# Projections of keys and queries in three rounded passes, another order around block 1's keys, and a rewritten end of the adapter

## The chip, the cores and the metric

The kernel runs on one Trainium2 chip with all 8 cores. Each core gets 8 of the 64 sequences and does the whole chain of layers for them alone; the weights are the same on every core and nothing is exchanged between cores. The metric is the device time in microseconds (us) of the slowest core.

## The reference

For x of shape (64, 64, 256) and a condition vector of 64 numbers per sequence, four layers follow one another. `t` is the condition.

```python
# L0: gated feed-forward, activations and weights quantised
h = x * ((cond @ norm_w.T + 1)[:, None] * rsqrt(mean(x*x) + 1e-6))
val, gate = split(h @ up_w.T, 2)
x = quantised(val * gelu(gate)) @ ternary(down_w).T + x
# L1: adaptive RMS norm, attention with 16 heads of 16, then SwiGLU
ada = lambda x, g, b: (t @ g.T)[:, None] * rmsnorm(x) + (t @ b.T)[:, None]
n = ada(x, attn_gamma_w, attn_beta_w)
q, k, v = n @ W_q.T, n @ W_k.T, n @ W_v.T
x = x + (t @ attn_alpha_w.T)[:, None] * (softmax(q k.T / 4) v) @ W_o.T
n = ada(x, ffn_gamma_w, ffn_beta_w)
x = x + (t @ ffn_alpha_w.T)[:, None] * (silu(n @ gate_w.T) * (n @ hidden_w.T) @ out_w.T + out_b)
# L2: layer norm with weight w and bias b, plus a bias from the condition, times w plus b again
x = (layernorm(x) * w + b + tanh(t @ lin_w.T + lin_b)[:, None]) * w + b
# L3: adapter of width 128; its two matrices are made for each sequence by a hypernetwork
down = relu(x @ (Wd + 0.1 * (t @ Wdd.T + bdd)).T + bd)
x = x + down @ (Wu + 0.1 * (t @ Wdu.T + bdu)).T + bu
```

## The kernel before, in words

A core holds 512 tokens: 4 tiles (T) of 128 tokens, that is 2 blocks (g) of 256 tokens. Each engine has its program written out by hand; the order on an engine is the order of the code, and semaphores join the engines. The stages are A (L0), B (attention), C (SwiGLU) and D (layer norm and adapter), and they overlap.

`three_pass` multiplies float32 numbers as three products of rounded halves: a number is split into `hi` (rounded by an `Identity` activation on ScalarE) and `lo` (the rest, by a subtraction on VectorE or GpSimd), and `hi*hi + hi*lo + lo*hi` is summed in PSUM. L0's up projection and all of C go this way. The projections of B use plain float32 matmuls.

The names that matter here:

- `hb[g]` is the normed and conditioned input of the attention of block g, made by two VectorE operations in `condition("B", g)`. `keys(g)`, `queries(g)`, `values(g)` are TensorE's projections of it; `keys_out`, `queries_out`, `values_out` are ScalarE's copies out of PSUM. GpSimd's `rsqrt_b(g)` gives the norm its factor.
- `score(b)`, `turn_probs(b)`, `attend(b)` are TensorE's steps for sequence b; `shift(b)` (VectorE) subtracts the row maximum, `exponent(b)` and `turned_out(b)` are ScalarE's. The loop over b has 8 rounds, block 1 is sequences 4 to 7.
- `hyper(k)`, k = 0 to 15, is the hypernetwork on one piece of 1 MB that SyncE's queue loads into a ring of 4 slots; `hyper_out(k)` copies it out.
- `quants(t)`, `quants_turn(t)`, `quants_out(t)`, `a_down(t)`, `a_residual(t)` are the last steps of stage A for tile t: round, transpose, copy, multiply, add.
- In C, `c_up(g, m)` makes one of 8 slices m of the hidden width, `silu_of` and `act_high` (ScalarE), `activate` (VectorE) and `act_low` (GpSimd) turn it into `act_hi` and `act_lo`, and `c_down(M, i)`, M = 8g + m, adds its share to tile i of the block. The last `act_lo` is made on VectorE. `c_residual`, `layer_stats` and `layer_norm` follow for each tile, `rsqrt_d` on GpSimd in between.
- In D, `d_turn(T)` transposes, `d_condition(T)` applies w squared and the condition's part, `d_down(T)`, `relu(T)`, `d_up(T)` are the adapter. The term `x` and the bias `bu` of L3 are made apart by `d_natural(T)` in the layout of the output (tokens on partitions): `xn * w2_nat + nat[N_LIN]`, on GpSimd for tiles 0 and 1 and on VectorE for tiles 2 and 3; `results_out(T)` on VectorE adds it to the adapter's result. `w2_nat` and `nat` are rows that take a way through DRAM to be spread over the partitions.
- `whole_weights(g, part, half)` (VectorE) adds the base matrix to the made ones, for two sequences at a time.

The tail of VectorE's program, as written:

```python
layer_norm(2); layer_norm(3)
d_condition(2); d_condition(3)
whole_weights(1, 1, 1)
results_out(0); results_out(1)
d_natural(2); results_out(2)
d_natural(3); results_out(3)
```

## Time and profile before

| | |
|---|---|
| median of 3 runs | 142.54 us (141.74 to 143.14) |
| profiled execution: its time, its span on the slowest core (core 0) | 142.51 us, 140.7 us |
| spans of the 8 cores | 139.1 to 140.7 us |
| busy share of the span | TensorE 91%, weight loads 66%, VectorE 63%, ScalarE 56%, GpSimd 40% |
| chain that ended last, by engine | TensorE 55%, VectorE 21%, GpSimd 8%, ScalarE 8%, issue 6% |
| mean busy share of the 16 DMA engines | nine tenths or more from about 3 to 95 us, near nothing from 116 us |

The span runs from the first to the last instruction of the slowest core. The time of an execution is 1.8 us more than that span. In the rows further down, times are in us from the start of the core's span; PE is TensorE, PEld its weight loads, DVE VectorE, ACT ScalarE, POOL GpSimd, SPq the DMA queue of SyncE.

### The profile page before, as it was taken

Reading aid. Unit: us, or ns where it says so; the run is one execution under the profiler, and the core shown is the slowest. Engines: PE = TensorE matmul, PEld = TensorE weight load, DVE = VectorE, ACT = ScalarE, POOL = GpSimd, SP = SyncE. Lnnn points to the kernel's source line nnn. Section 1 sums busy time; section 2 is a strip of 40 time slices with the busy share of each in tenths; the row PEclk is TensorE's granted clock in tenths of the full one; section 3 lists DMA queues with packets and bytes.
Section 4 is the critical chain, followed back from the end, with each engine's and each line's share of the span. In section 5 each row is a group of like instructions: output and inputs, shape, how many; then the busy total and the mean of one; then the engine's idle time right before and its main releaser. Section 6 shows DMA issues by size and latency. Waiting matters only on the chain.

```text
span 140.7 us, 2983 instructions; the slowest of 8 cores (139.1 to 140.7 us)
## 1 busy us (share of the span) xinstructions
PE 128.2 (91%) x1130; PEld 92.9 (66%) x1130; DVE 88.3 (63%) x190; ACT 78.2 (56%) x158; POOL 56.1 (40%) x83
## 2 busy tenths in 40 slices
PE   6989999999989899999996988999999999997590
PEld 2438677677556766577565556779798999986250
DVE  0068777699793157654385478651647169996793
ACT  4179665993479969975986268541443344131120
POOL 4024983000200008696369020332325668992500
PEclk9999999999999999999999999999999999999965
DMA  4999999998999999999999999997034970000013
GB/s 103 322 275 268 216 387 412 321 320 267 408 312 332 367 289 348 374 272 345 314 315 354 309 310 282 299 210 177 6 62 85 270 249 15 0 0 0 0 46 110
DMA packets 9405, 32.89 MB, mean 234 GB/s; under 512 B 1365, under 2 KB 4334, under 8 KB 6574
## 3 DMA queue, kind: packets, MB, share of 16 engines
q1 hardware_dynamic: 9072, 32.15, 73.8%
q10 hardware_dynamic: 318, 0.55, 1.0%
q8 instruction: 9, 0.15, 0.5%
q14 instruction: 6, 0.05, 0.1%
HBM read 30.04 MB, written 2.65 MB: 232 GB/s over the span
## 4 chain that ended last, share of the span: by engine, by line
PE 55%; DVE 21%; POOL 8%; ACT 8%; issue 6%; POOLq 0%; DVEq 0%
PE bank_h L1176 7%; PE bank_pair L76 4%; PE bank_h L1103 4%; PE bank_pair L1243 3%; PE bank_pair L78 3%; PE bank_pair L77 3%; PE bank_g L1291 3%; PE bank_p L1253 2%; POOL act_lo L499 2%; DVE wu L1007 2%; POOL wa_lo L443 2%; DVE prod L791 2%; PE bank_p L78 2%; PE bank_p L76 2%; PE bank_p L77 2%
## 5 line engine op out<-in xcount | busy, mean ns | idle before, releaser
L499 POOL TENSOR_TENSOR act_lo<-act_f,act_hi 128x256 fp32r<-128x256 f32 x15 | 11.9, 795 | 22.1 <-ACT act_hi L733 22.1
L1176 PE MATMUL bank_h<-ring,small 128*32 128x512 f32 x128 | 16.9, 601 | 0.0
L491 POOL TENSOR_TENSOR wc_lo<-wc_raw,wc_hi 128x1024 fp32r<-128x1024 f32 x6 | 14.1, 2363 | 5.8 <-ACT wc_hi L586 4.6
L409 POOL TENSOR_SCALAR mean_sq<-sumsq 128x2 f32<-128x2 f32 x6 | 1.2, 196 | 33.9 <-ACT xn L535 33.4
L733 ACT ACTIVATE act_hi<-act_f 128x256 fp32r<-128x256 f32 x16 | 6.7, 419 | 13.0 <-DVE act_f L989 13.0
L921 DVE TENSOR_REDUCE s_max<-bank_pair 128x8 f32<-128x512 f32 x8 | 5.5, 690 | 9.3 <-PE bank_pair L1243 9.3
L76 PE MATMUL bank_pair<-h_hi,wc_hi 128*128 128x256 f32 x32 | 9.4, 292 | 0.8 <-issue 0.8
L76 PE MATMUL bank_p<-h_hi,wc_hi 128*128 128x256 f32 x32 | 9.1, 283 | 0.0
L77 PE MATMUL bank_pair<-h_lo,wc_hi 128*128 128x256 f32 x32 | 8.9, 279 | 0.0
L78 PE MATMUL bank_pair<-h_hi,wc_lo 128*128 128x256 f32 x32 | 8.9, 278 | 0.0
L77 PE MATMUL bank_p<-h_lo,wc_hi 128*128 128x256 f32 x32 | 8.9, 278 | 0.0
L78 PE MATMUL bank_p<-h_hi,wc_lo 128*128 128x256 f32 x32 | 8.9, 277 | 0.0
L1103 PE MATMUL bank_h<-quant 128*128 128x512 bf16 x18 | 6.3, 516 | 1.2 <-DVE quant L850 1.2
L76 PEld LDWEIGHTS bank_pair<-h_hi,wc_hi 128*128 128x128 f32 x32 | 6.0, 189 | 2.0 <-issue 1.1
L1243 PEld LDWEIGHTS bank_pair<-km,q 64*128 64x128 f32 x64 | 4.2, 186 | 4.8 <-issue 2.4
L724 ACT ACTIVATE silu<-bank_pair 128x256 f32<-128x256 f32 x8 | 3.1, 384 | 7.4 <-PE bank_pair L78 7.3
L797 DVE TENSOR_REDUCE part_max<-prod 128x1 f32<-128x256 f32 x16 | 6.5, 419 | 0.5
L586 ACT ACTIVATE wc_hi<-wc_raw 128x1024 fp32r<-128x1024 f32 x6 | 6.3, 1053 | 0.6 <-ACT nat_rows L709 0.6
L578 ACT ACTIVATE hy_out<-bank_h 128x512 f32<-128x512 f32 x8 | 4.8, 594 | 3.3 <-PE bank_h L1176 3.3
L989 DVE TENSOR_TENSOR act_f<-bank_p,silu 128x256 f32<-128x256 f32 x8 | 3.4, 421 | 4.8 <-ACT silu L724 4.8
L673 ACT ACTIVATE prob<-prob 128x512 f32<-128x512 f32 x8 | 5.0, 630 | 2.4 <-DVE prob L924 2.3
L989 DVE TENSOR_TENSOR act_f<-bank_pair,silu 128x256 f32<-128x256 f32 x8 | 3.4, 422 | 4.6 <-ACT silu L724 4.5
(228 smaller groups left out, 392.8 us busy)
## 6 DMA issues: line engine op xcount, KB each, us to landing
ring<-w_hyper SPq DMA_DIRECT2D x16, 1024.0 KB, 11.7
wc_raw<-w_ffn SPq DMA_DIRECT2D x3, 1024.0 KB, 10.3
ring<-w_up SPq DMA_DIRECT2D x3, 512.0 KB, 8.4
nat<-natural_rows SPq DMA_DIRECT2D x2, 768.0 KB, 10.6
ring<-w_down SPq DMA_DIRECT2D x1, 1024.0 KB, 15.1
wb<-w_attn SPq DMA_DIRECT2D x1, 1024.0 KB, 17.9
adapter_weights<-hy_out SPq DMA_DIRECT2D x16, 64.0 KB, 7.3
adapter_weights<-hy_more SPq DMA_DIRECT2D x16, 64.0 KB, 6.3
```

Source lines behind the costliest of these rows:

```text
L76: tensor.matmul(out, s_hi, m_hi, start=start, stop=False)
L77: tensor.matmul(out, s_hi, m_lo, start=False, stop=False)
L78: return tensor.matmul(out, s_lo, m_hi, start=False, stop=stop)
L491: pool.tensor_tensor(wc_lo[:, i, cols], wc_raw[:, i, cols], wc_hi[:, i, cols].bitcast(F32), ALU.subtract).then_inc(ffn_lo_made, 1)
L499: pool.tensor_tensor(act_lo[:, m], act_f[:, m % 2], act_hi[:, m].bitcast(F32), ALU.subtract).then_inc(act_lo_made, 1)
L586: act.activation(wc_hi[:, i, cols], wc_raw[:, i, cols], ACT.Identity).then_inc(ffn_hi_made, 1)
L733: act.activation(act_hi[:, m], act_f[:, m % 2], ACT.Identity).then_inc(act_hi_made, 1)
L797: dve.tensor_reduce(part_max[:, t, q:q + 1], prod[t][:, q * QW:(q + 1) * QW], mybir.AxisListType.X, ALU.max, apply_absolute_value=True).th ...
L989: dve.tensor_tensor(act_f[:, m % 2], c_u[m % 2][:, BT:2 * BT], silu[:, m % 2], ALU.mult).then_inc(c_prod_done, 1)
L1103: pe.matmul(bank_h[:, :], quant[:, 0, 0:P], quant[:, 0, 0:512], start=True, stop=True)
L1176: ins = pe.matmul(bank_h[32 * j:32 * (j + 1), :], cond2[:, :], slot_of(HYPER_PIECE[k])[:, j * 512:(j + 1) * 512], start=True, stop=True)
L1243: ins = pe.matmul(s_ps[:, r, c * P:(c + 1) * P], q_half[g][rows, c * BS + s].rearrange("p a b -> p (a b)"), km[g][rows, :, c * BS + s], st ...
```

## The change

1. Keys and queries of both blocks go through `three_pass`. GpSimd splits the two weight matrices once into `wqk_hi` and `wqk_lo` (two copies, two subtractions), behind a wait for the weights and ahead of `rsqrt_b(0)`. For each block ScalarE's `rows_high(g)` and VectorE's `rows_low(g)` split `hb[g]`. `values` keeps float32.
2. On TensorE `hyper(3)` and `a_down(2)` stand ahead of `keys(0)`; on ScalarE `hyper_out(3)` stands ahead of `keys_out(0)`. `keys(1)` moves from the end of round 2 into round 3, and `keys_out(1)` behind `exponent(3)`.
3. The adapter's term `x + bu` is made by TensorE: ScalarE's `bias_up` adds `bu` to `x_t`, and `d_straight` multiplies it by the identity into the PSUM bank to which `d_up` then adds. Both `d_natural`, `w2_nat` and the third kind of natural rows go away, and `results_out` becomes a copy on ScalarE.
4. From M = 12 on TensorE does `c_down(·, 0)` first and `c_down(·, 1)` later. On VectorE `whole_weights(1, 1, 0)` moves behind the last `act_lo`, and `whole_weights(1, 1, 1)` between the two norms.

```diff
@@ GpSimd
                 pool.memset(v_bd[:, :, :, :, :].rearrange("p a b c d -> p (a b c d)"), 0.0).then_inc(v_zero, 1)
+                pool.wait_ge(wb_ld, 16)
+                for part in (KEY, QUERY):
+                    pool.tensor_copy(wqk_hi[:, part], wb[:, part]).then_inc(wqk_hi_made, 1)
+                for i, part in enumerate((KEY, QUERY)):
+                    pool.wait_ge(wqk_hi_made, i + 1)
+                    pool.tensor_tensor(wqk_lo[:, part], wb[:, part], wqk_hi[:, part].bitcast(F32), ALU.subtract).then_inc(wqk_lo_made, 1)
                 rsqrt_b(0)
...
-                    if m in (4, 5):
-                        d_natural(m - 4)
@@ ScalarE
+                def rows_high(g):
+                    act.wait_ge(n_h_made, g + 1)
+                    act.activation(h_hi[g][:, :, :], hb[g][:, :, :], ACT.Identity).then_inc(hb_hi_made, 1)
...
                 hyper_out(2)
+                rows_high(0)
                 quants_out(2)
...
+                hyper_out(3)
                 keys_out(0)
-                hyper_out(3)
                 quants(3)
...
                 for b in range(NB):
-                    if b == 3:
-                        keys_out(1)
...
                     exponent(b)
+                    if b == 2:
+                        rows_high(1)
+                    if b == 3:
+                        keys_out(1)
...
-                for T in range(TILES):
-                    relu(T)
+                def bias_up(T):
+                    g, i = divmod(T, 2)
+                    tok = slice(i * P, (i + 1) * P)
+                    for c in range(DC):
+                        act.wait_ge(d_xt_made, DC * T + c + 1)
+                        act.activation(x_b[:, g, c, tok], x_t[:, g, c, tok], ACT.Identity, bias=b_up[:, c:c + 1]).then_inc(d_xb_made, 1)
+
+                def results_out(T):
+                    g, i = divmod(T, 2)
+                    act.wait_ge(d_out_done, T + 1)
+                    act.activation(result[:, T], d_out[g][i][:, 0:D], ACT.Copy).then_inc(d_res_made, 1)
...
@@ VectorE
+                def rows_low(g):
+                    dve.wait_ge(hb_hi_made, g + 1)
+                    dve.tensor_tensor(h_lo[g][:, :, :], hb[g][:, :, :], h_hi[g][:, :, :].bitcast(F32), ALU.subtract).then_inc(hb_lo_made, 1)
...
                 largest(3, 3)
+                rows_low(0)
                 quantise(3)
...
                         condition("B", 1)
+                        rows_low(1)
...
@@ TensorE
                 def project(g, which):
+                    pe.wait_ge(hb_hi_made, g + 1)
+                    pe.wait_ge(hb_lo_made, g + 1)
+                    pe.wait_ge(wqk_lo_made, 2)
                     for o in range(DC):
+                        cols = slice(o * P, (o + 1) * P)
                         for c in range(DC):
-                            ins = pe.matmul(proj_bank(g, which)[:, o * BT:(o + 1) * BT], wb[:, which, c, o * P:(o + 1) * P],
-                                            hb[g][:, c], start=(c == 0), stop=(c == DC - 1))
+                            ins = three_pass(pe, proj_bank(g, which)[:, o * BT:(o + 1) * BT], (wqk_hi[:, which, c, cols], wqk_lo[:, which, c, cols]),
+                                             (h_hi[g][:, c], h_lo[g][:, c]), c == 0, c == DC - 1)
...
+                def d_straight(T):
...
+                    for c in range(DC):
+                        pe.matmul(d_out[g][i][:, c * P:(c + 1) * P], x_b[:, g, c, i * P:(i + 1) * P], ident[:, :], start=(c == 0), stop=False)
...
-                    if 3 <= M < FC or M >= FC + 3:
+                    if 3 <= M < FC or FC + 3 <= M < FC + 4:
                         c_out(M - 3)
+                    if M >= FC + 4:
+                        c_down(M - 3, 0)
```

On TensorE, at the end of stage A and the start of stage B (`bank_g` takes the keys of block 0, `bank_h` is `hyper`, the `bank_u` projection is the queries, `wd_q,q_t` is `a_down(2)`, `ident_bf,quant` is `quants_turn`), the program before reads:

```order
L1158 MATMUL bank_p<-ident_bf,quant 128x128 x7
L1196 MATMUL bank_g<-hb,wb 128x256 [waits w_rec_made,wb_ld,n_h_made]
L1196 MATMUL bank_g<-hb,wb 128x256 x3
L1176 MATMUL bank_h<-ring,small 32x512 [waits hy_made,ring_ld2]
L1176 MATMUL bank_h<-ring,small 32x512 x3
L1196 MATMUL bank_u<-hb,wb 128x256 [waits a_prod_done]
L1196 MATMUL bank_u<-hb,wb 128x256 x3
L1168 MATMUL bank_t<-wd_q,q_t 128x256 [waits a_resid_done,qt_made]
L1168 MATMUL bank_t<-wd_q,q_t 128x256 x7
```

and now, the keys' first products at the end:

```order
L1190 MATMUL bank_h<-ring,small 32x512 x3
L1182 MATMUL bank_t<-wd_q,q_t 128x256 [waits a_resid_done,qt_made]
L1182 MATMUL bank_t<-wd_q,q_t 128x256 x7
L76 MATMUL bank_g<-h_hi,wqk_hi 128x256 [waits b_hb_hi_made,b_hb_lo_made,w_rec_made,b_wqk_lo_made,wb_ld,n_h_made]
L77 MATMUL bank_g<-h_lo,wqk_hi 128x256
```

The keys stand two steps later, and `a_down(2)`, which waits for ScalarE's `quants_out(2)` (`qt_made`), stands ahead of them.

On VectorE, from the last `activate` to the norm of tile 2, the program before reads:

```order
L1007 TENSOR_TENSOR wu<-wu,base 128x512 [waits wu_ld1]
L989 TENSOR_TENSOR act_f<-bank_p,silu 128x256 [waits c_act_lo_made,c_act_hi_made,c_silu_done]
L1082 TENSOR_TENSOR act_lo<-act_f,act_hi 128x256 [waits c_act_hi_made]
L997 TENSOR_TENSOR y_t<-bank_pair,nat 128x256 [waits c_y_done]
L1000 TENSOR_TENSOR X<-X,y_t 128x256 [waits c_bias_made,c_scaled]
```

and now:

```order
L1020 TENSOR_TENSOR act_f<-bank_p,silu 128x256 [waits c_act_lo_made,c_act_hi_made,c_silu_done]
L1101 TENSOR_TENSOR act_lo<-act_f,act_hi 128x256 [waits c_act_hi_made]
L1038 TENSOR_TENSOR wu<-wu,base 128x512 [waits wu_ld1]
L1028 TENSOR_TENSOR y_t<-bank_pair,nat 128x256 [waits c_y_done]
L1031 TENSOR_TENSOR X<-X,y_t 128x256 [waits c_bias_made,c_scaled]
```

The addition to `wu` now stands in the place where VectorE waits for `c_y_done`.

On TensorE, the end of the program for tiles 2 and 3 reads before:

```order
L1384 MATMUL bank_g<-x_t,wd 64x64 [waits d_relu_done,wd_made,d_xt_made]
L1384 MATMUL bank_g<-x_t,wd 64x64 x7
L1400 MATMUL bank_p<-wu,down 64x256 [waits wu_made,d_relu_done]
L1400 MATMUL bank_p<-wu,down 64x256
L1400 MATMUL bank_pair<-wu,down 64x256 [waits c_scaled,wu_made,d_relu_done]
L1400 MATMUL bank_pair<-wu,down 64x256
```

and now:

```order
L1402 MATMUL bank_g<-x_t,wd 64x64 [waits d_relu_done,wd_made,d_xt_made]
L1402 MATMUL bank_g<-x_t,wd 64x64 x7
L1416 MATMUL bank_p<-ident,x_b 128x128 [waits d_xb_made]
L1416 MATMUL bank_p<-ident,x_b 128x128
L1425 MATMUL bank_p<-wu,down 64x256 [waits wu_made,d_relu_done]
L1425 MATMUL bank_p<-wu,down 64x256
L1416 MATMUL bank_pair<-ident,x_b 128x128 [waits c_scaled,d_xb_made]
L1416 MATMUL bank_pair<-ident,x_b 128x128
L1425 MATMUL bank_pair<-wu,down 64x256 [waits wu_made,d_relu_done]
L1425 MATMUL bank_pair<-wu,down 64x256
```

Two float32 matmuls by the identity stand ahead of each tile's last product.

## Rows read from the trace of the kernel before

**Rows 1.** Timeline, ScalarE, 39 to 50 us: start, us, engine line op tiles

```profile
41.85 1.02 ACT L573 ACTIVATE q_t<-bank_p 128x1024 bf16<-128x1024 bf16 x1 [0.23 <-PE bank_p L1158]
...
44.30 1.25 ACT L660 ACTIVATE km<-bank_g,small 128x512 f32<-128x512 f32 x2
...
45.91 1.16 ACT L568 ACTIVATE quant<-prod,minus_half 128x1024 bf16<-128x1024 f32 x1
46.95 1.27 ACT L654 ACTIVATE q<-bank_u,small 128x512 f32<-128x512 f32 x2
```

**Rows 2.** Timeline, TensorE, 41 to 49 us

```profile
41.65 1.95 PE L1196 MATMUL bank_g<-hb,wb 128*128 128x256 f32 x8
...
46.35 1.04 PE L1168 MATMUL bank_t<-wd_q,q_t 128*128 128x256 bf16 x8
...
48.28 0.71 PE L1243 MATMUL bank_pair<-km,q 64*128 64x128 f32 x8 [0.44 <-ACT q L654]
```

**Rows 3.** Timeline, TensorE, second and last of 24 passes of c_up(0, 0)

```profile
86.80 0.28 PE L77 MATMUL bank_pair<-h_lo,wc_hi 128*128 128x256 f32 x1
...
89.39 0.28 PE L78 MATMUL bank_p<-h_hi,wc_lo 128*128 128x256 f32 x1
```

**Rows 4.** Timeline, VectorE and TensorE, 57 to 65 us and 85 us

```profile
57.91 0.69 DVE L842 TENSOR_TENSOR hb<-hb,CT 128x512 f32<-128x512 f32 x1
...
58.66 1.99 PE L1196 MATMUL bank_u<-hb,wb 128*128 128x256 f32 x8 [0.35 <-DVE hb L842]
...
60.58 0.72 PE L1243 MATMUL bank_pair<-km,q 64*128 64x128 f32 x8
...
61.34 0.69 DVE L921 TENSOR_REDUCE s_max<-bank_pair 128x8 f32<-128x512 f32 x1 [2.74 <-PE bank_pair L1243]
...
62.41 1.99 PE L1196 MATMUL bank_g<-hb,wb 128*128 128x256 f32 x8
...
64.34 1.97 PE L1227 MATMUL bank_u<-wb,hb 128*64 128x128 f32 x32
...
85.81 0.69 DVE L847 TENSOR_TENSOR h_lo<-h,h_hi 128x512 fp32r<-128x512 f32 x1 [0.70 <-ACT h_hi L590]
```

**Rows 5.** Timeline, VectorE and GpSimd, 117 to 123 us

```profile
117.56 1.28 DVE L1007 TENSOR_TENSOR wd<-wd,base 128x512 f32<-128x512 f32 x2
...
120.34 2.37 DVE L1007 TENSOR_TENSOR wu<-wu,base 128x512 f32<-128x512 f32 x2
...
120.99 1.18 POOL L503 TENSOR_TENSOR result<-xn,w_nat 128x256 f32<-128x256 f32 x1
```

**Rows 6.** Timeline, the end: VectorE, TensorE, ScalarE, 128 to 139 us

```profile
128.99 0.42 DVE L997 TENSOR_TENSOR y_t<-bank_pair,nat 128x256 f32<-128x256 f32 x1 [0.78 <-PE bank_pair L78]
...
130.39 0.65 PE L1400 MATMUL bank_u<-wu,down 128*64 128x256 f32 x4
...
133.35 0.60 DVE L1027 SCALAR_TENSOR_TENSOR x_t<-bank_t,l_w,CT 128x128 f32<-128x128 f32 x2
...
134.01 0.69 PE L1384 MATMUL bank_h<-x_t,wd 128*64 128x64 f32 x16
...
134.74 0.37 ACT L739 ACTIVATE down<-bank_h,small 128x128 f32<-128x128 f32 x1 [3.93 <-PE bank_h L1384]
...
138.06 0.42 DVE L1044 TENSOR_TENSOR result<-bank_pair,result 128x256 f32<-128x256 f32 x1
```

**Rows 7.** Timeline and DMA view of core 1: load of the attention weights, GpSimd

```profile
13.53 0.47 SPq L354 DMA_DIRECT2D wb<-w_attn  x1
...
wb<-w_attn SPq DMA_DIRECT2D x1, 1024.0 KB, 19.7
...
38.35 0.19 POOL L409 TENSOR_SCALAR mean_sq<-sumsq 128x2 f32<-128x2 f32 x1 [13.36 <-ACT xn L535]
```

**Rows 8.** The page's costliest groups: GpSimd's subtractions | busy, mean ns | idle

```profile
L491 POOL TENSOR_TENSOR wc_lo<-wc_raw,wc_hi 128x1024 fp32r<-128x1024 f32 x6 | 14.1, 2363 | 5.8 <-ACT wc_hi L586 4.6
```

**Rows 9.** Windows of core 0: us, busy us of PE, PEld, DVE, ACT, POOL, granted TensorE clock

```profile
135.00:136.00 1.00, 1.00 (x16) 0.58 (x13) 1.00 (x4) 0.48 (x2) 0.00 (x0) 0.53 0.00 0
```

107 lines of the change are left out of this document (54 added, 53 removed).

## The prediction

> **What bounds the kernel now.** I read the chain of waits first, then each engine's timeline where the change touches it. The table of the profile gives TensorE 55% of the chain and VectorE 21%; there is no one engine to relieve, so each stretch has to be read by itself. Three stretches are touched. From 41 to 49 us ScalarE sets the pace: between the copy of the transposed quants at 41.85 and the end of the queries' copy at 48.2 it has no idle time but the 0.23 us ahead of it, and score(0) starts at 48.28 behind it [rows 1, 2]. From there to the end of the attention TensorE works nearly without a gap, except where block 1's conditioned rows are late (0.35 us ahead of keys(1)) [rows 4]. From 115 to 139 us VectorE sets the pace: it makes the activations, the whole adapter weights, the norms and the results, and its last result starts at 138.06, ends at 138.48, and 2.2 us of storing are left to the span's 140.7 [rows 6]. The DMA engines are nearly full to 95 us, but the chain shows no wait for them in the touched stretches, and the change takes bytes away.
>
> **Three passes in place of float32.** A projection of one block is 8 float32 passes at 0.24 us: the busy 1.95 us are 1.92 from start to start, as keys(1) at 58.66 and score(3) at 60.58 show [rows 2, 4]. In c_up the same shape, 128x256 in rounded halves, starts a pass every (89.39 - 86.80) / 22 = 0.118 us [rows 3]. Twelve of them are 1.41 us. So each of the four projections gets 0.51 us shorter on TensorE. What they need first is paid by others: GpSimd's split of the weights, and for each block one ScalarE and one VectorE step. From the conditioned row's end to the start of the subtraction is 0.70 us, and the subtraction itself 0.69, the row at 85.81 [rows 4].
>
> **Block 0.** ScalarE was free at 41.62 (41.85 less the 0.23 idle) [rows 1]. Now rows_high(0) takes its place for about 0.6, so quants_out(2) starts at 42.2 and ends at 43.25. TensorE has done hyper(3) by then and waits for that copy: a_down(2) goes from 43.25 to 44.2 (1.04 busy, 0.1 of it beside the next step) [rows 2]. keys(0) then takes 1.41, to 45.6, its result is seen at 45.75. rows_low(0) is done by 42.9, ahead of that, and costs nothing but 0.7 on a rounding that ScalarE wants only at 47. From the keys' copy to the queries' copy ScalarE took 46.95 - 44.30 = 2.65, with hyper_out(3), some 0.45 (1.61 to the quants' row, less 1.15 for the copy), in it; that one now lies ahead, in ScalarE's own gap, so 2.2: the queries' copy starts at 47.95. score(0) came 1.33 behind it [rows 1, 2], so 49.3. **Cost: 1.0 us.** The projections' shorter time is lost here because the keys stand behind a ScalarE copy.
>
> **Block 1.** All runs 1.0 later up to the conditioned rows: 58.60 becomes 59.6 [rows 4]. hb_hi takes it to 60.3, hb_lo to 61.0, or to 61.5 if GpSimd slows it. GpSimd starts its first subtraction of C's weights (2.36 us each) on the same semaphore [rows 8], and the pair of additions to wu took 2.37 beside GpSimd against 1.28 for the pair at 117.56, so 1.19 against 0.64 each [rows 5]. Here the two do overlap; I take 1.1. TensorE no longer stands idle: it was ready at 58.31, and does score(3), the transposes and attend(1), 62.41 - 60.58 = 1.83, in the meantime: ready for keys(1) at 61.15 [rows 4]. The next limit is not TensorE. shift(3) stands behind rows_low(1) on VectorE (two steps of 0.7), then exponent(3), 0.6 like half of the two-step copies, then the keys' copy (1.25) [rows 1, 4]; only then values(1) may write. That is 64.3 to 64.8, against 64.34 before [rows 4]. TensorE's own work, keys and queries at 2.8, ends at 64.0 to 64.3 and waits a little. **Front in all: 0 to +0.5; I take +0.3**, as the contended row is the nearer one. So of 2.0 us of TensorE work that are saved, and 0.35 of wait, nothing arrives at values(1). Behind it the order is as before, and the shift stays as it is to the end of C.
>
> The row at 120.34 shows VectorE slowed beside GpSimd. The Trainium skill, "GPSIMD Engine Reference", section "Key points", says that the two share their SBUF interfaces and contend when a VectorE instruction has two SBUF inputs. rows_low is such an instruction, so the rule speaks against this part of the change; by the rule the front costs +0.4, without contention nothing.
>
> **GpSimd's split of the weights.** No row shows a copy of 128x512 on GpSimd. Its cost lies between nothing and that of the two-input subtraction, 2.36 / 2 = 1.18 [rows 8]; I take 0.8. Two copies and two subtractions are then 4.0 us, at most 4.7. On core 1, where the weights land last, that is from 13.53 + 19.7 = 33.2 to 37.2 or 37.9, and rsqrt_b(0) behind it in the queue is wanted at 38.35 [rows 7]. So it is hidden on every core, by 0.4 us in the worst case, and block 0's rows have another 1.3 us (42.9 against 44.2) ahead of the keys.
>
> **The last slices of C.** GpSimd's four d_natural steps (one is the 1.18 us row) go away. Beside them VectorE's additions to wu took 2.37; half of that stretch still lies beside act_lo, so I expect 1.5 to 1.8 [rows 5]. The next pair should gain some 0.4 in the same way. GpSimd's act_lo(14) no longer stands behind a d_natural. And one addition (0.6) leaves the place ahead of the last activate. In sum the last act_lo is ready some 1.5 us earlier. With tile 0's products first, c_y of tile 2 is done at 127.2, against 128.95; the y_t behind it moves from 128.99 to 127.3 [rows 6]. The nine remaining products of c_down at 3 x 0.118 = 0.35 keep TensorE busy to 128.55. Tile 3's residual follows directly on VectorE, and its norm is ready at 131.5.
>
> **The end.** TensorE is the next to be late. From 128.55 it has d_down(0), d_down(1) (0.55 each, 0.69 busy with the end of the last pass), and twice d_straight and d_up. d_up is 0.5 (0.65 busy) [rows 6]. d_straight has no row: two float32 matmuls of 128 columns are four passes at half of 0.24, so 0.48; it can't be below 0.24 (two passes, as if it were a transposition) nor above 0.96 (as 256 columns). Sum 3.0, so d_turn(2) runs at 131.55 and d_condition(2) starts at 131.95, against 133.35: **-1.4** [rows 6]. From there, before, it took 5.13 to the end of the last result (133.35 to 138.48), because six VectorE steps and an addition to wu stand in a row. Now: x_t(2) 0.6, x_t(3) 0.6; d_down(2) from 132.55, relu(2) 0.73 behind its start (134.01 to 134.74) at 133.3 [rows 6]; bias_up(3), two ScalarE steps of some 0.3; relu(3) at 134.15; on TensorE d_straight(2), d_up(2), d_straight(3), d_up(3) from 133.65 to 135.6; ScalarE's copy of tile 3 from 135.8 to 136.2. That is 4.25: **-0.9**. With 0.24 or 0.96 for d_straight it would be -1.3 or 0. The tail in all: -2.3, from -1.2 to -2.8.
>
> **Sum.** The profiled execution: 140.7 of span and 1.8 around it, 142.5, which is the median of the runs shown. 142.5 + 0.3 - 2.3 = **140.5 us**.
>
> **Rivals.**
> 1. The front pays back: rows_low(1) is not slowed and GpSimd's contention falls wholly away in C. Then 0 and -2.8: 139.7 us. For it: the wu additions are the dearest of their line. Against: GpSimd's subtraction and rows_low(1) are released by the same semaphore, 0.7 us apart.
> 2. The activations stay the limit: VectorE's additions still meet act_lo in every pair, the last act_lo comes only 0.6 earlier, and the norms of tiles 2 and 3 wait for it. The tail is then -0.6 and -0.7, in all 141.5 us. For it: the pair of 2.37 began before the first d_natural did [rows 5].
> 3. TensorE at half clock at the end. On core 0 the granted clock was 0.53 from 135 to 136 us [rows 9], between the 2.4 and 1.2 GHz levels, behind a stretch in which TensorE waited for the norms; no one waited for it then, as VectorE was later. Now the end of the path is TensorE's. If the clock falls only for the last two d_up and d_straight, it costs 1.0: 141.5 us. **The slower case**: it falls from d_turn(2) on. The path from 131.5 to 135.6 is some 4.0 us of TensorE work or waits on it; at half clock that is +3.5 to +4.0, in all 144.3 us. It decides as soon as the granted clock is 0.5 before 132 us. Against it: with the waits for the norms gone, TensorE is busier from 125 us on than before.
> 4. GpSimd's split ends late. If the copies are as dear as subtractions and all four are slowed by VectorE by half, 7 us, they end on core 1 at 40.2, 1.9 late; of that 1.3 is cover: +0.6, 141.1 us.
> 5. The change does less than it says: ScalarE's added work (bias_up, the copies) is as late as VectorE's was. ScalarE was idle for 3.93 us ahead of relu(2) [rows 6], so this is unlikely: 142.3 us.
>
> **How the numbers follow.** The forecast (139.9 to 141.1) 0.48, rival 1 0.14, rival 2 0.14, rival 3 with its small price 0.07 and as the slower case 0.06, rival 4 0.05, rival 5 0.06. The measurement tells 1% (1.4 us) from no change at best. Faster by over 1%, that is under 141.1: the forecast, rival 1 and a part of rival 4, 0.64. Slower by over 1%: 0.06, and 0.01 for the rest. The range of 139.2 to 142.3 leaves out the slower case and the edge of rivals 1 and 5.
>
> **What would show it.** In the profile after: twelve passes at 0.118 in each projection; score(0) some 1.0 us later and values(1) within 0.4 of before; a wait of keys(0) that ends with ScalarE's copy of quants; rows_low(1) near 1.1 us; the pair of additions to wu under 1.9; c_y of tile 2 some 1.5 us earlier; four passes for each d_straight; the last result on ScalarE about 2.3 us earlier against the front's shift. The prediction is wrong if score(0) is not later, if another engine than ScalarE ends the wait of the keys, or if the last stretch on TensorE is at half clock.

## The result

The changed kernel takes **144.08 us** (median of six runs, 143.19 to 144.34), the kernel before 142.20 (six runs, 141.74 to 143.14). The ratio is **1.011, 95% interval 1.008 to 1.015**: 1.9 us slower, where 140.5 was forecast, and outside the range. A few executions that lie well above the others of their kernel (two of the five of e9, one to two of the ten of e1, e3, e12, e13 and e15) are left out of the ratios below, but not out of the medians and of the counts of fallen clocks.

The slowest core is one whose clock fell. From the list of cores of the changed kernel, with their spans and their mean granted TensorE clock:

```profile
core 0: 140.0 us, clock 1.000
...
core 2: 141.4 us, clock 0.988
core 3: 140.3 us, clock 1.000
...
core 7: 139.4 us, clock 1.000
```

In each of the six runs the slowest core, in one of them level with a core at 1.000, is one whose mean clock is 0.988. The 16 cores of that kind in the six runs have a median span of 141.6 us, the 32 others one of 140.2. A table by stretch shows what 0.988 stands for: us, busy us of each engine with the number of instructions, granted clock, DMA share, GB/s. Core 2 first:

```profile
46.00:50.00 4.00, 2.51 (x29) 2.01 (x27) 0.00 (x0) 4.00 (x6) 0.00 (x0) 1.00 1.00 373
50.00:54.00 4.00, 4.00 (x39) 3.59 (x38) 1.38 (x2) 1.67 (x5) 0.00 (x0) 0.57 1.02 307
```

Core 3, which did not fall:

```profile
50.00:54.00 4.00, 4.00 (x56) 2.90 (x54) 1.96 (x4) 2.81 (x7) 0.00 (x0) 1.00 1.05 330
```

For some 3.4 us ((1 - 0.57) x 4 / 0.5) core 2's TensorE is at its lower level of 1.2 GHz, right behind a stretch in which it was busy for 2.51 of 4 us. Core 3 was busy for the same 2.51 us there and did not fall, so it doesn't hit every core. On core 2 it hits the values' projection. Its timeline on TensorE (start, us, line, output and inputs; in brackets the idle time ahead and what ended it), to be held against [rows 2, 4]:

```profile
41.37 0.62 PE L1172 MATMUL bank_p<-ident_bf,quant 128*128 128x128 bf16 x8 [0.47 <-ACT quant L564]
...
43.28 1.05 PE L1182 MATMUL bank_t<-wd_q,q_t 128*128 128x256 bf16 x8 [0.28 <-ACT q_t L569]
...
48.16 0.62 PE L1172 MATMUL bank_p<-ident_bf,quant 128*128 128x128 bf16 x8 [0.96 <-ACT quant L564]
49.32 0.71 PE L1261 MATMUL bank_pair<-km,q 64*128 64x128 f32 x8 [0.53 <-ACT q L655]
49.96 3.53 PE L1245 MATMUL bank_g<-wb,hb 128*64 128x128 f32 x32
...
64.52 0.36 PE L76 MATMUL bank_u<-h_hi,wqk_hi 128*128 128x256 f32 x1 [1.71 <-DVE h_lo L872]
```

The values' projection took 1.97 us before and takes 3.53 here. And keys(1), which waited 0.35 us before [rows 4], waits 1.71 for VectorE's rows_low(1). That is this row of VectorE, between two of GpSimd:

```profile
61.34 2.37 POOL L495 TENSOR_TENSOR wc_lo<-wc_raw,wc_hi 128x1024 fp32r<-128x1024 f32 x1 [2.00 <-DVE hb L867]
...
61.96 2.31 DVE L872 TENSOR_TENSOR h_lo<-hb,h_hi 128x512 fp32r<-128x512 f32 x1 [0.70 <-ACT h_hi L586]
...
63.68 2.83 POOL L495 TENSOR_TENSOR wc_lo<-wc_raw,wc_hi 128x1024 fp32r<-128x1024 f32 x1
```

VectorE's subtraction ends at 64.27, 0.56 us behind the end of GpSimd's first one (63.71). The second one of GpSimd, which starts meanwhile, takes 2.83 us; the ones that meet no such operation take 2.37.

To see the rest without the clock, I take core 7 of both kernels; its clock fell in neither, and the two started alike (quants_turn(2) at 41.14 and 41.05). Core 0, whose rows stand ahead of the prediction, isn't used here: it lost 1.08 us at 74.9 in a stall of TensorE's issue that no other core of that run had. Before, on core 7 (values(1), last act_lo, x_t(2), last result):

```profile
64.28 1.97 PE L1227 MATMUL bank_u<-wb,hb 128*64 128x128 f32 x32
126.22 0.43 DVE L1082 TENSOR_TENSOR act_lo<-act_f,act_hi 128x256 fp32r<-128x256 f32 x1 [0.48 <-ACT act_hi L733]
131.76 0.60 DVE L1027 SCALAR_TENSOR_TENSOR x_t<-bank_t,l_w,CT 128x128 f32<-128x128 f32 x2
136.47 0.42 DVE L1044 TENSOR_TENSOR result<-bank_pair,result 128x256 f32<-128x256 f32 x1
```

After, on core 7, with TensorE's steps of the end, which answer to [rows 6]:

```profile
65.60 1.64 PE L1245 MATMUL bank_u<-wb,hb 128*64 128x128 f32 x26
125.62 0.43 DVE L1101 TENSOR_TENSOR act_lo<-act_f,act_hi 128x256 fp32r<-128x256 f32 x1 [0.48 <-ACT act_hi L736]
128.51 0.69 PE L1402 MATMUL bank_h<-x_t,wd 128*64 128x64 f32 x16
...
129.59 0.71 PE L1416 MATMUL bank_u<-ident,x_b 128*128 128x128 f32 x4
130.11 0.38 DVE L1051 TENSOR_SCALAR xn<-X,moments,rstd 128x256 f32<-128x256 f32 x1
130.24 0.65 PE L1425 MATMUL bank_u<-wu,down 128*64 128x256 f32 x4
130.82 0.71 PE L1416 MATMUL bank_pair<-ident,x_b 128*128 128x128 f32 x4
...
132.04 0.44 PE L1383 MATMUL bank_t<-ident,xn 128*128 128x128 f32 x2
132.52 0.61 DVE L1060 SCALAR_TENSOR_TENSOR x_t<-bank_t,l_w,CT 128x128 f32<-128x128 f32 x2 [0.57 <-PE bank_t L1383]
133.19 0.69 PE L1402 MATMUL bank_h<-x_t,wd 128*64 128x64 f32 x16 [0.48 <-DVE x_t L1060]
...
136.88 0.38 ACT L764 ACTIVATE result<-bank_pair 128x256 f32<-128x256 f32 x1 [0.84 <-PE bank_pair L1425]
```

VectorE's pair of additions to wu, core 2, which answers to [rows 5]:

```profile
122.09 1.82 DVE L1038 TENSOR_TENSOR wu<-wu,base 128x512 f32<-128x512 f32 x2
```

Core 7's stretches, the first one counted from its quants_turn(2):

| stretch, core 7 | before | after | difference | forecast |
|---|---|---|---|---|
| to values(1) | 23.14 | 24.55 | +1.41 | +0.3 |
| values(1) to last act_lo | 61.94 | 60.02 | -1.92 | -1.5 |
| last act_lo to x_t(2) | 5.54 | 6.90 | +1.36 | +0.1 |
| x_t(2) to the end of the last result | 5.13 | 4.74 | -0.39 | -0.9 |

Sum +0.46. A core at half clock adds 1.56 (3.53 - 1.97), and 142.20 + 0.46 + 1.56 = 144.2, against 144.08 measured. So there are three things to test: the front's 1.41, the clock, and the end's -0.95 in place of -2.3.

### The profile page after: what moved, and what is told of

It is laid out like the page before. It is cut to its first block, busy times and chain, and to the rows that moved or that the text cites. A ratio compares the mean times of both kernels' runs of the same rounds, so it can differ in the third digit from the quotient of the medians.

```text
span 141.4 us, 3055 instructions; the slowest of 8 cores (139.4 to 141.4 us)
## 1 busy us (share of the span) xinstructions
PE 130.2 (92%) x1162; PEld 96.0 (68%) x1162; DVE 86.8 (61%) x184; ACT 83.0 (59%) x172; POOL 56.2 (40%) x79
## 4 chain that ended last, share of the span: by engine, by line
PE 63%; DVE 13%; ACT 11%; issue 6%; POOL 6%; DVEq 0%; ACTq 0%; POOLq 0%
PE bank_h L1190 7%; PE bank_pair L76 4%; PE bank_h L1117 4%; PE bank_pair L78 3%; PE bank_pair L77 3%; PE bank_pair L1261 3%; PE bank_g L1309 3%; PE bank_g L1245 2%; PE bank_o L76 2%; ACT quant L564 2%; PE bank_u L76 2%; PE bank_p L1271 2%; PE bank_o L78 2%; PE bank_o L77 2%; POOL wa_lo L445 2%
## 5 line engine op out<-in xcount | busy, mean ns | idle before, releaser
L495 POOL TENSOR_TENSOR wc_lo<-wc_raw,wc_hi 128x1024 fp32r<-128x1024 f32 x6 | 14.6, 2450 | 6.5 <-ACT wc_hi L582 4.5
L76 PEld LDWEIGHTS bank_p<-h_hi,wc_hi 128*128 128x128 f32 x32 | 6.0, 189 | 0.3 <-DVE act_f L1020 0.3
L538 ACT ACTIVATE wa_hi<-ring 128x512 fp32r<-128x512 f32 x8 | 4.7, 620 | 2.7 <-DMA ring<-w_up 2.7
```

Of the source, the lines that this page charges most:

```text
L76: tensor.matmul(out, s_hi, m_hi, start=start, stop=False)
L495: pool.tensor_tensor(wc_lo[:, i, cols], wc_raw[:, i, cols], wc_hi[:, i, cols].bitcast(F32), ALU.subtract).then_inc(ffn_lo_made, 1)
```

## The experiments

Each set ran on one chip, with its own runs of the kernel before; ratios are against those. "Fell" counts runs in which some core had a mean clock of 0.98 to 0.99; the set of e5 to e8 had a clock of its own, as told at e8. The mean doesn't tell where a core fell. The traces show four places: 50 to 54 us and 63 to 67 us, behind the waits of the changed front; 11 to 15 us on one core each of e3, e4 and e16, ahead of the stretches that the change touches; and 132 to 139 us in kernels with the end of before (before itself, e2, e18), where the last result came at most 0.2 us later for it. So a count of 1 in 10 can be the third place, and those of e2 and e18 hold the fourth.

| kernel | median us | before there | ratio, 95% interval | fell |
|---|---|---|---|---|
| e1_tail | 141.13 | 142.07 | 0.991 (0.988 to 0.995) | 0 of 10 |
| e2_front | 144.78 | 142.07 | 1.019 (1.015 to 1.023) | 4 of 4, the end in it |
| e3_late_split | 142.43 | 142.07 | 0.999 (0.996 to 1.002) | 7 of 10 |
| e4_keys_first | 143.70 | 142.07 | 1.013 (1.008 to 1.017) | 4 of 4 |
| e5_no_straight | 141.00 | 143.58 | 0.984 (0.979 to 0.989) | - |
| e6_order_before | 142.63 | 143.58 | 0.994 (0.993 to 0.996) | - |
| e7_fill | 144.94 | 143.58 | 1.009 (1.007 to 1.012) | - |
| e8_front_mended | 142.34 | 143.58 | 0.992 (0.989 to 0.995) | - |
| e9_changed_again | 144.49 | 142.65 | 1.016 (1.014 to 1.019) | 5 of 5 |
| e10_fill_again | 142.71 | 142.65 | 1.004 (1.000 to 1.008) | 1 of 10 |
| e11_turn_early | 141.09 | 142.65 | 0.990 (0.986 to 0.995) | 1 of 10 |
| e12_mended | 141.16 | 142.65 | 0.991 (0.988 to 0.994) | 1 of 10 |
| e13_fill_keys_only | 143.58 | 142.13 | 1.008 (1.004 to 1.011) | 7 of 10 |
| e14_wait_alone | 149.65 | 142.13 | - | see there |
| e15_tail_again | 141.18 | 142.13 | 0.993 (0.990 to 0.996) | 1 of 10 |
| e16_no_straight_again | 139.79 | 142.13 | 0.982 (0.977 to 0.988) | 1 of 4, at 11 us |
| e17_wait_score | 142.37 | 142.14 | 1.000 (0.997 to 1.003) | 0 of 10 |
| e18_front_mended_alone | 141.60 | 142.14 | 0.998 (0.994 to 1.002) | 10 of 10, in the trace at the end alone |

### The two halves

**e1_tail**: the kernel before with the hunks of the end alone.

```diff
                 d_down(1)
+                d_straight(0)
                 d_up(0)
...
                     for c in range(DC):
                             ins = pe.matmul(proj_bank(g, which)[:, o * BT:(o + 1) * BT], wb[:, which, c, o * P:(o + 1) * P],
```

> The kernel before with the changed end alone: natural rows cut to two, x_b and d_straight, results by ScalarE, tile 0's products first, no d_natural on GpSimd. Projections, their order and the rest of the front stay in float32 as before. Theory: on the cores of the changed kernel whose clock never fell, C and the end together gave back 0.9 us (from values(1) to the end of the last result), so here 142.2 - 0.9 = 141.3 us, ratio 0.994; the last act_lo comes 1.9 us earlier against values(1), and 1.3 of that are lost until x_t(2), because TensorE is late. Rival: the end gains nothing by itself, and what looks like a gain is the front's lateness being absorbed further on (transfers had more time): then 142.2 or more, ratio 1.00 to 1.005.

**e2_front**: the hunks of the front alone.

```diff
+                hyper(3)
+                a_down(2)
                 keys(0)
-                hyper(3)
                 queries(0)
-                a_down(2)
...
                 d_down(1)
                 d_up(0)
```

> The kernel before with the changed front alone: three-pass projections, GpSimd's split of the weights, rows_high, rows_low, and the new order around keys(0) and keys(1). The end is that of before. Theory: score(0) +0.9 and values(1) +1.4 in all, passed on unchanged to the end: 143.6 us, and on most runs one core with a clock at half for about 3.5 us behind score(0), which adds up to 1.5: 144.4 to 145.1, ratio 1.015 to 1.02. Rival: the front's lateness is absorbed in C, since VectorE or the weights are the limit there: under 142.9, ratio 1.00 to 1.005.

Both theories held: 0.991 (repeated: 0.993) and 1.019. The end gains about 1 us, the front loses 2.7, and the halves add up to the whole (+1.8 us against +1.9 and, in e9, +1.8). No core fell in e1_tail; in the trace of e2_front cores 3 and 7 did, from 63.6 us on, behind the wait of keys(1).

### GpSimd beside rows_low(1)

**e3_late_split**

```diff
-                pool.wait_ge(n_h_made, BLOCKS)
+                pool.wait_ge(hb_lo_made, BLOCKS)
                 for i in range(3):
```

> The changed kernel; GpSimd's first subtraction of C's weights waits for rows_low(1) (VectorE's h_lo of block 1) instead of the conditioned rows, so the two don't overlap. Theory: rows_low(1) falls from 2.31 to 0.69 us, keys(1) starts 1.6 us earlier, values(1) 1.3 to 1.6 earlier, and that arrives at the end: 144.1 - 1.5 = 142.6 us, ratio 1.003 to before. Rival a: the 2.31 is not GpSimd's doing (the rows beside ScalarE's copy, or the DMA's writes), h_lo stays above 2: 144.1, ratio 1.013. Rival b: h_lo is short but shift(3) right behind it is slowed in its place, values(1) gains under 0.5: 143.7.

The same VectorE row, core 1 of e3_late_split:

```profile
60.61 0.69 DVE L872 TENSOR_TENSOR h_lo<-hb,h_hi 128x512 fp32r<-128x512 f32 x1 [0.70 <-ACT h_hi L586]
...
64.59 0.66 PE L1245 MATMUL bank_u<-wb,hb 128*64 128x128 f32 x8
```

2.31 us became 0.69, and values(1) comes 22.95 us behind quants_turn(2) on this core, against 24.55: 1.6 earlier. The theory held to the row and in the time (142.43). The runs split by the clock: three without a fall had a median of 141.09, five with one 142.51, and two more with one took 143.51 and 143.86. **A fall costs a run 1.4 us**, by the first eight. In the trace the one core that fell in the touched stretch did so at 50.7 us, behind the wait ahead of score(0), which this kernel still has.

### The order around keys(0)

**e4_keys_first**

```diff
                 hyper(3)
-                a_down(2)
                 keys(0)
                 queries(0)
+                a_down(2)
 # ScalarE:
+                keys_out(0)
                 hyper_out(3)
-                keys_out(0)
```

> The changed kernel with block 0's order nearly as before: TensorE does hyper(3), keys(0), queries(0), a_down(2) (the down projection last), ScalarE copies the keys ahead of hyper_out(3). Three passes and all else stay. Theory: keys(0) starts at 43.2 instead of 44.2, score(0) 0.9 earlier, TensorE's waits of 0.96 and 0.54 us ahead of score(0) shrink to about 0.3 and 0.5, and with them the clock fall behind score(0) goes: granted clock 1.0 from 48 to 54 us on all cores in all runs. Then 144.1 - 0.9 - 1.4 = 141.8 us, ratio 0.997. Rival: the fall is not due to the waits but to what follows (values(0) and the stream of transposes), it stays: 143.2 us, mean clock 0.988 still on one core or more in each run, ratio 1.007.

Wrong in both numbers. score(0) came 0.3 earlier, not 0.9 (7.63 behind quants_turn(2), against 7.94): keys(0) can't start ahead of rows_low(0), at 43.6, and with hyper_out(3) behind the keys' copy the queries' copy got nothing of it. And the clock still fell, but elsewhere: in the trace cores 0 and 7 are at 0.50 from 64 to 66 us, behind the wait of keys(1). So there are two places, and each can fall without the other.

**e8_front_mended**: e3's line, and on TensorE alone

```diff
                 hyper(3)
-                a_down(2)
                 keys(0)
+                a_down(2)
                 queries(0)
```

> The changed kernel with GpSimd's subtraction behind rows_low(1) (as in e3_late_split) and, on TensorE alone, keys(0) ahead of a_down(2); ScalarE's order is that of the changed kernel, with hyper_out(3) ahead of the keys' copy. In e4_keys_first the keys' result waited for ScalarE's hyper_out(3) no more but the queries' copy did, and score(0) gained 0.26 of 0.9. Theory: keys(0) starts at 43.5, its copy at 45.1, the queries' copy ends 0.5 earlier than in e4, score(0) 0.7 to 0.8 earlier than in the changed kernel (7.2 to 7.3 us behind quants_turn(2), against 7.09 before), TensorE's waits ahead of it shrink. So 142.4 of e3 less 0.7, and falls of the clock in fewer runs: 141.4 us, ratio 0.995. Rival: weights' transfers or the hyper ring become the limit behind values(1) (TensorE's waits for w_hyper at 70 to 74 us): nothing gained over e3, 142.4.

score(0) is now 7.27 us behind quants_turn(2) (0.68 earlier), values(1) 22.26, which is 0.88 *ahead* of the kernel before. The chip of this set had a clock of its own: mean 0.97 to 0.98 on nearly all cores, also of the kernel before (0.95 to 0.98), in the traces from stretches at 0.81 around 20 to 30 and 118 us and not from half clock. So its ratio (0.992) is good only within the set.

### Filling the waits

**e7_fill**, **e10_fill_again**

```diff
                 queries(0)
+                busy(s_ps[:, 0, :], 8)
                 quants_turn(3)
+                busy(s_ps[:, 0, :], 4)
 # keys(1):
+                        busy(proj_bank(1, KEY)[:, 0:BT], 12)
                     project(g, KEY).then_inc(k_done, 1)
```

> The changed kernel with TensorE kept busy in its three waits of the front: 8 rounded 128x256 matmuls ahead of quants_turn(3), 4 ahead of score(0), 12 ahead of keys(1), into banks that are overwritten afterwards; they fit into the waits of 0.96, 0.54 and 1.71 us. Nothing gets earlier by them. Theory: the fall to half clock behind score(0) on one or more cores comes from those waits, so it is gone in all runs (mean clock 0.997 or more on every core), and the time is that of the cores that never fell: 144.1 - 1.5 = 142.6 us, ratio 1.003. Rival: the fall comes from the work or the other engines in that stretch; then one or more cores at 0.988 in most runs and 144.1 us.

> The changed kernel once more, unaltered, as the control of e10_fill_again on the same chip. On the chip of the second set the kernel before was itself 1.5 us slower and its clock stood near 0.81 from 20 to 36 us, so e7_fill's 144.9 has nothing to be held against. Theory: 1.0112 of before again, with a core at half clock behind score(0) or behind rows_low(1) in most runs. Rival: on this chip there is no such fall, then 1.003.

> The kernel of e7_fill again (8, 4 and 12 idle-filling matmuls in TensorE's three waits of the front), now beside the changed kernel itself. Theory: the waits are what brings the clock down, so no core falls to half in the stretch from 48 to 70 us, and it is 1.0 to 1.5 us faster than the changed kernel on the same chip. Rival: the same as the changed kernel within 0.3 us.

e7's set had no run of the changed kernel on its chip. In the next, the changed kernel gave 144.49 again, the filled one 142.71: 1.8 us less by work that nobody needs. Core 4 of e9_changed_again:

```profile
62.00:68.00 6.00, 4.98 (x32) 4.88 (x34) 4.14 (x5) 2.58 (x5) 5.33 (x3) 0.72 0.96 331
```

Core 4 of e10_fill_again:

```profile
62.00:68.00 6.00, 6.00 (x62) 5.68 (x64) 4.81 (x5) 4.04 (x7) 6.00 (x3) 1.00 0.99 317
```

Values(1) isn't earlier in the filled kernel than on an unfallen core of the changed one (24.48 against 24.56 behind quants_turn(2)), so what is gained is the clock's. The theory held, but for one fallen core in ten runs, whose place no trace shows.

**e13_fill_keys_only** (against e10_fill_again)

```diff
-                busy(s_ps[:, 0, :], 8)
                 quants_turn(3)
-                busy(s_ps[:, 0, :], 4)
```

> The changed kernel with the 12 filling matmuls ahead of keys(1) alone; the two waits ahead of score(0) stay. Theory: each wait brings the clock down by itself on the cores that it hits, so the falls behind keys(1) (62 to 68 us) are gone and those behind score(0) (50 to 54 us) stay: one or more cores near 0.988 in most runs, 1.010 of before, near the changed kernel's 1.0112 and 1.0163. Rival: the fall behind score(0) is rare and the long wait ahead of keys(1) was the one that counted: 1.004, as with all fillers.

Seven of ten runs had a fallen core, 1.008. That is the theory's side, though 1.004 to 1.011 lies between the two. Its traced execution had no fall, so the place of the remaining ones isn't seen, only that the filler ahead of keys(1) doesn't take them away.

### A wait without the rounded passes

**e14_wait_alone** (from e1_tail)

```diff
 # ScalarE b == 2: rows_high(1); VectorE b == 2: rows_low(1); TensorE:
-                    if b == 2:
-                        keys(1)
                     if b == 3:
+                        pe.wait_ge(hb_lo_made, 1)
+                        keys(1)
                         queries(1)
                         values(1)
```

> The changed end alone (as in e1_tail, which never showed a fall in ten runs) with nothing of the front's change but a wait: ScalarE's rows_high(1) and VectorE's rows_low(1) ahead of keys(1), and keys(1) one round later, behind rows_low(1) and attend(1). The projections stay in float32 and use neither result. Theory: the wait is enough. Keys(1) starts near 61.9 and values(1) 1.4 us later, and on one or more cores in most runs the clock is at half from 62 to 67 us, which costs up to 1.5 more: 141.1 + 1.4 + 1.2 = 143.7 us, ratio 1.011. Rival: only the rounded passes behind the wait bring the clock down; all cores stay at 1.0: 142.5, ratio 1.002.

Neither. All four runs took 149.4 to 149.8 us, with two, four or eight cores at a mean clock near 0.896, always in pairs. Core 2:

```profile
62.00:66.00 4.00, 3.54 (x16) 2.96 (x16) 3.79 (x5) 1.89 (x3) 4.00 (x2) 1.00 1.01 334
66.00:70.00 4.00, 4.00 (x49) 2.65 (x48) 0.00 (x0) 2.83 (x5) 0.94 (x1) 0.84 0.95 341
70.00:100.00 30.00, 29.83 (x325) 19.52 (x322) 17.80 (x27) 18.25 (x34) 10.93 (x9) 0.81 0.88 270
100.00:138.00 38.00, 38.00 (x299) 36.22 (x299) 22.87 (x53) 12.96 (x34) 16.11 (x25) 0.81 0.23 63
```

From the values' projection on, the clock stays at 0.81, between the two levels, until TensorE's work ends; no core went to half on the way. TensorE had waited 1.50 us and then done keys, queries and values of block 1 in float32, 5.6 us without a break. In the kernels before and e1_tail other work stands between them, and in the changed one keys and queries are rounded passes. The Trainium skill, "TensorE: Matmul & The Clock Gate", section "Seeing it yourself", describes a peak-current limiter that takes a whole die to 13/16 (0.8125) once a third core on it runs dense matmuls. The level agrees. "Whole die" doesn't: in this trace cores 2, 3, 6 and 7 fell, and 0, 1, 4 and 5 of the same two dies stayed at 1.00. Pairs of cores with mean clocks of 0.82 to 0.93 also stand in two of the five runs of e9 and two of the ten of e13, so the fall to 0.81 isn't peculiar to this kernel; only here it is in every run. What sets it off was not tried further, and so the run says nothing on the question it was made for.

**e17_wait_score** (from e1_tail)

```diff
                 hyper_out(3)
+                for i in range(2):
+                    act.activation(h_hi[i][:, :, :], hb[0][:, :, :], ACT.Identity)
                 quants(3)
```

> The changed end alone (as in e1_tail, float32 projections, front of before) with two more ScalarE copies of 128x512 ahead of quants(3), some 1.0 us, whose results nothing reads. So TensorE waits about 1.0 us ahead of quants_turn(3) and 0.45 ahead of score(0), as in the changed kernel, but behind float32 projections. In e14_wait_alone a wait of 1.5 us ahead of float32 projections brought no half clock, but a mean of 0.81 from 67 us to the end on both cores of some pairs. Theory: a wait ahead of score(0) is enough for half clock behind it; on one or more cores in most runs the clock is at half for some 3.5 us from 49 us on: 141.15 + 1.0 + 1.2 = 143.3 us, ratio 1.008. Rival: it takes the rounded passes ahead of the wait; all cores stay at 1.0: 142.1, ratio 1.000.

The rival: TensorE waited 0.77 and 0.53 us at the two places, and no core fell in ten runs. The 1.03 us that score(0) and values(1) came later arrived in full (1.2 us over e15_tail_again's 141.18, each from its own set). So a lateness at the front is passed on one to one, and waits of 0.77 and 0.53 us behind float32 work brought no fall.

### The front without its waits

**e18_front_mended_alone** (from e2_front)

```diff
-                pool.wait_ge(n_h_made, BLOCKS)
+                pool.wait_ge(hb_lo_made, BLOCKS)
...
-                a_down(2)
                 keys(0)
+                a_down(2)
                 queries(0)
```

> The kernel before with the changed front alone (as in e2_front) and its two mends: GpSimd's subtraction of C's weights behind rows_low(1), and keys(0) ahead of a_down(2) on TensorE. The end is that of before. e2_front gave 1.0189. Theory: values(1) now comes 0.9 us earlier than before, 2.3 earlier than in e2_front, and the waits that cost the clock shrink: 1.0189 less 2.3 us and less 1.0 of falls is 0.996, 141.6 us. Rival: what is early at values(1) waits for the ring of w_hyper or is lost in C, where VectorE sets the pace: 1.000 to 1.003.

1.019 became 0.998 (0.994 to 1.002): all that the front lost hung on two waits, and with them mended the three-pass projections gain 0.8 us at most, by the interval, and perhaps nothing. The last act_lo is 84.1 to 84.4 us behind quants_turn(2) on seven cores, against 85.0 to 85.2 on seven cores before. In the trace three cores fell, from 132.5 us on, and their last results came no later behind the last act_lo than the others'.

### The end

**e5_no_straight**, **e16_no_straight_again** (from e1_tail, the same for all four tiles)

```diff
                 d_down(1)
-                d_straight(0)
                 d_up(0)
...
-down[:, g, tok], wu[:, 2 * T + s], start=False, stop=True)
+down[:, g, tok], wu[:, 2 * T + s], start=True, stop=True)
```

> The changed end alone (as in e1_tail) without its d_straight: the four float32 matmuls by the identity that add the adapter's input and bias are left out, so that part of the sum is missing from the output. It prices them on the path. In the trace each d_straight and d_up pair takes 1.22 us from start to start, 0.64 of it d_straight. Theory: TensorE is what ends last, so d_turn(2) runs when xn(2) is ready, 1.3 us earlier, tile 3's chain then bounds it, and the end comes 1.6 us earlier (1.2 to 2.0): 141.1 - 1.6 = 139.5 us. Rival: ScalarE and VectorE are just behind TensorE, so it gains under 0.6: 140.6.

> The kernel of e5_no_straight once more (d_straight left out, so that the adapter's input and bias are missing from the output), beside e15_tail_again on the same chip. From the last act_lo to the last result its trace had 9.59 us against 11.25 with d_straight. Theory: 1.2 to 1.6 us faster than e15_tail_again, ratio about 0.982. Rival: under 0.6 us, since the slowest core is set by C and not by the end.

The control beside it, e15_tail_again, is e1_tail unaltered.

> The kernel of e1_tail once more, as the control of the two beside it. Theory: 0.991 of before again, mean clock 0.997 or more on every core. Rival: none; it says how far chips differ.

It gave 0.993. On that chip 141.18 became 139.79: **1.4 us for d_straight**, which this kernel leaves out together with its part of the output. From the start of the last act_lo to that of the last result it is 9.58 us without and 11.26 with it; before it was 10.25.

**e6_order_before**: c_down in the order of before.

```diff
-                    if M >= FC + 4:
-                        c_down(M - 3, 0)
+                    if M >= FC + 3:
+                        c_out(M - 3)
```

> The changed end alone (as in e1_tail) with c_down in the order of before: both tiles of a slice together, three slices left behind the last c_up, instead of tile 0's products first and seven slices of tile 1 kept for the end. Theory: keeping them was the loss, since TensorE has room for them while VectorE sets the pace and none at the end; from the last act_lo to d_down(0) 1.45 us again instead of 2.9, the residual X(2) 1.65 behind the last act_lo instead of 2.0, x_t(2) some 1.0 earlier, the end 0.8 to 1.4 earlier: 140.0 us. Rival (the prediction's own view): tile 0 first lets the residual and the norm of tile 2 start earlier, and without it tile 2's c_y comes 0.7 to 1.0 later: 141.9 us.

Both were right in part. Last act_lo of e6_order_before, its x_t(2) and last result, core 4:

```profile
127.38 0.43 DVE L1078 TENSOR_TENSOR act_lo<-act_f,act_hi 128x256 fp32r<-128x256 f32 x1 [0.48 <-ACT act_hi L719]
...
133.24 0.60 DVE L1037 SCALAR_TENSOR_TENSOR x_t<-bank_t,l_w,CT 128x128 f32<-128x128 f32 x2
...
137.70 0.38 ACT L747 ACTIVATE result<-bank_pair 128x256 f32<-128x256 f32 x1 [0.84 <-PE bank_pair L1398]
```

5.86 us to x_t(2) in place of 6.90, so the 1.0 us is there. But the last act_lo itself came 83.56 us behind quants_turn(2), against 83.02 on the same core of e5_no_straight beside it, because c_up(1, 7) stands behind tile 1's products: the last act_f waited 0.35 us for the silu of it. On the other cores of that trace the last act_lo came 83.5 to 85.3 behind quants_turn(2), against 83.0 to 83.4 in e5_no_straight. The order moves that work from one side of the last act_lo to the other. Whether it gains a tenth or two these runs don't tell: 0.994 is from another chip than 0.991.

**e11_turn_early** (from e1_tail) and **e12_mended** (the changed kernel with e3's and e8's mends, too)

```diff
                 d_up(0)
+                d_turn(2)
                 d_straight(1)
                 d_up(1)
-                d_turn(2)
                 d_turn(3)
```

> The changed end alone (as in e1_tail) with d_turn(2) on TensorE ahead of d_straight(1) and d_up(1), so that x_t(2) is made while TensorE does those. In e1_tail d_turn(2) ran 1.5 us behind xn(2), and TensorE then stood for 0.48 us until x_t(2) was there. Theory: that 0.48 goes, x_t(2) comes 1.2 earlier but TensorE's work up to the last d_up stays the limit: 0.5 us faster than e1_tail, ratio 0.9911 - 0.0035 = 0.9875. Rival: VectorE's d_condition(2) now meets layer_norm(3) and delays tile 3 by as much: 0.991.

> All three mends in the changed kernel: GpSimd's subtraction behind rows_low(1), keys(0) ahead of a_down(2) on TensorE, d_turn(2) ahead of d_straight(1). Theory: 0.9919 of e8_front_mended, less 0.5 us for the end: 0.988, 140.5 us on a chip where before takes 142.2. It should beat both kernels, and e11_turn_early by nothing or little, since its front gains 0.9 us at values(1) but falls of the clock cost it as much in some runs. Rival: falls in most runs, 0.998.

The turn gains 0.34 us in the trace (10.92 from the last act_lo to the last result, against 11.26), too little for the ratio to show. **e12_mended beats both kernels**: 0.991, with one fallen core in ten runs, as in e11 and e15. It doesn't beat the end alone (0.990 in e11). Its cores have a median span of 137.7 us against 138.4 in e11, but the slowest of eight sets the time; in the traced execution one core waited 0.77 us for the ring of w_hyper at 73 us. The traces of the kernels before and after have no such wait between 60 and 84 us, those of e3, e11, e16 and e18 have one on a core or two.

## Why the prediction was wrong

**Three passes, block 0, GpSimd's split: right.** The passes come every 0.119 us ((46.59 - 43.97) / 22 on core 7), score(0) 0.86 later (forecast 1.0), TensorE's wait ahead of a_down(2) ends with ScalarE's copy. On core 1 the split took 3.7 us (forecast 4.0), two copies 1.17 and two subtractions 2.54, done 1.6 us ahead of rsqrt_b(0). On core 5 it took 5.3, more than the 4.7 given as the most, and was hidden too.

**Block 1: the term was mis-sized, +0.3 for +1.41.** Up to the conditioned rows all was as forecast, 0.86 late. Then rows_low(1) took 2.31, where I had 1.1 with 1.19 as the worst end. That the two engines get in each other's way was right; the price was taken as a rate, 1.19 for 0.64, from the pair of additions to wu [rows 5]. The rows of before show something else, on core 0:

```profile
120.23 0.79 POOL L499 TENSOR_TENSOR act_lo<-act_f,act_hi 128x256 fp32r<-128x256 f32 x1
120.34 1.22 DVE L1007 TENSOR_TENSOR wu<-wu,base 128x512 f32<-128x512 f32 x1
...
121.49 1.23 DVE L1007 TENSOR_TENSOR wu<-wu,base 128x512 f32<-128x512 f32 x1
```

The first addition ends 0.54 us behind the end of GpSimd's act_lo (121.56 against 121.02), the second 0.55 behind that of the GpSimd row at 120.99 (122.72 against 122.17), rows_low(1) 0.56 behind that of the subtraction. So what VectorE pays is the rest of the GpSimd operation that was running when it started, and GpSimd's operations were short there (0.79 and 1.18) and long here (2.37). An estimate from these rows of before: GpSimd's subtraction from 59.6 to 62.0, and 0.55 more, so rows_low(1) ends at 62.5 where I had 61.5, and the term is some +1.3 instead of +0.3. The Trainium skill, "GPSIMD Engine Reference", section "Key points", names contention of GpSimd with VectorE instructions of two SBUF inputs; the trace agrees, with 0.69 us for rows_low(1) apart from GpSimd's subtraction (e3) and 2.31 beside it. values(1) then follows the queries' last pass at once, so it is the wait of keys(1) that makes it late.

**The clock: rival 3 named the mechanism and not the place.** I looked for a fall where the end's path ran through TensorE. At the end there was none in the trace; it came behind the waits that the change itself puts in the front. The lateness ahead of score(0) I had listed and costed as lateness alone; ahead of keys(1) I had expected 0.35 us of wait at most (61.15 to 61.5), and it was 1.71. The step that failed is that the clock behind these waits was put at nothing: its price there is 1.4 to 1.8 us (e3, e10), on some core in every run of the changed kernel. What was shown: filling the waits brings the fallen runs from 5 of 5 to 1 of 10; mending rows_low(1) alone leaves 7 of 10, filling ahead of keys(1) alone 7 of 10; both mends of the front, with d_turn(2) early, leave 1 of 10, no more than two kernels with the front of before (e11, e15). **Open**: why e17's waits of 0.77 and 0.53 us behind float32 work bring no fall, and those of 0.96 and 0.53 behind rounded passes do. It may be their size or what ran ahead of them.

**The last slices: right, -1.9 for -1.5.** The pair of additions to wu took 1.82 (forecast 1.5 to 1.8), the residual X(2) came 1.55 earlier against values(1).

**The end: mis-sized, +1.0 for -0.8.** Three terms. TensorE's rest of c_down ran until 2.89 us behind the start of the last act_lo, not 2.26 (+0.63): the nine products began 0.54 us ahead of it, behind a wait of 0.38 for GpSimd's act_lo of slice 14, where I had 0.89 ahead, and took 3.43 us for 3.15. d_straight was 0.65 and d_up 0.58 from start to start, for 0.48 and 0.5, in two pairs ahead of x_t(2) (+0.5) and two behind it (+0.5). Together that is 1.6 of the 1.8 us by which the end was missed. My estimate for d_straight scaled the 256-column pass by its columns; a pass of 128 columns costs 0.16 in it, not 0.12.

**What it comes to.** Without the clock the sum would have been 142.2 + 1.4 - 0.95 = 142.7, already outside the range and no gain. None of the three signs came that the prediction names for being wrong. What failed were its steps: rows_low(1) at 2.31 for 1.1, values(1) 1.41 late for 0.4 at most, the end 1.0 longer for 0.8 shorter, and a clock that no term of the sum held.

## What to carry over

A wait added on TensorE's path has two prices, its length and the clock behind it, and the second is paid by one or a few cores of eight, which are the ones that count; so read the granted clock of every core, stretch by stretch. Where a two-input VectorE step is put on the path, look for what GpSimd does in those microseconds and which semaphore starts it, and count the rest of its operation, not a factor: here one changed wait was worth 1.6 us. And work put off to the end to let something else go first must fit into what is idle there.
